# Regrouping the value products and by-query products in the attention loop of a small vision tower

**Profile.** How to read it: one execution, slowest core, us unless ns; L and a number is a source line. 1 busy time by engine, 2 the same in 40 slices (tenths; PEclk the granted TensorE clock), 3 DMA queues, 4 the chain that set the end, 5 groups by cost and what they waited for, 6 DMA issues and landing times.

```text
span 575.4 us, 12945 instructions
## 1 busy us (share of the span) xinstructions
PE 532.8 (93%) x4230; PEld 183.5 (32%) x4234; DVE 459.9 (80%) x542; ACT 354.0 (62%) x624; POOL 80.0 (14%) x180
## 2 busy tenths in 40 slices
PE   7979998665999999999999999999998988999996
PEld 5232333131233333333333333333332532232221
DVE  2646596979799999999999999999999466775653
ACT  1000122231788888888898988889897455445442
POOL 9600110111301010010100001010001340210100
PEclk9968999955899999999999999999999789999999
DMA  7900078393122323232222323232243000100000
GB/s 273 233 13 1 1 213 227 117 241 110 40 73 82 81 79 80 58 89 71 82 78 71 83 59 88 72 83 77 70 131 94 12 9 12 41 0 20 18 19 18
DMA packets 51095, 46.33 MB, mean 81 GB/s; under 512 B 26265, under 2 KB 39034, under 8 KB 51066
## 3 DMA queue, kind: packets, MB, share of 16 engines
q1 hardware_dynamic: 51066, 45.94, 29.1%
HBM read 29.75 MB, written 16.17 MB: 80 GB/s over the span
## 4 chain that ended last, share of the span: by engine, by line
PE 68%; DVE 4%; DMA 1%; issue 1%; ACT 1%; SPq 1%; DVEq 0%; ACTq 0%
PE ps L1398 25%; PE ps L1310 13%; PE ps L1383 13%; PE ps L1535 5%; PE ps L1561 5%; PE ps L1415 2%; DVE nmax L868 2%; PE ps L1387 1%; PE ps L1324 1%; PE ps L1548 1%; DVE probs L1142 1%; PE ps L1440 1%; DMA maxima<-max_t 1%; SPq L413 1%; PE ps L1428 0%
## 5 line engine op out<-in xcount | busy, mean ns | idle before, releaser
L724 ACT ACTIVATE probs<-ps 128x512 f32<-128x512 f32 x512 | 278.1, 596 | 65.4 <-PE ps L1383 55.6
L868 DVE TENSOR_REDUCE nmax<-ps 128x1 f32<-128x1024 f32 x256 | 302.0, 1218 | 19.7 <-PE ps L1310 10.3
L1398 PE MATMUL ps<-probs,v_ring 128*32 128x256 f32 x2048 | 166.4, 398 | 0.0
L1310 PE MATMUL ps<-k_ring,q_ring 48*128 48x512 bf16 x512 | 103.3, 400 | 6.6 <-DVE nmax L868 6.6
L1383 PE MATMUL ps<-q_ring,k_ring 51*128 51x512 bf16 x512 | 104.0, 389 | 5.5 <-DMA q_ring<-maxima 1.5
L1310 PEld LDWEIGHTS ps<-k_ring,q_ring 48*128 48x128 bf16 x512 | 24.9, 94 | 113.6 <-issue 99.9
L1398 PEld LDWEIGHTS ps<-probs,v_ring 128*32 128x32 f32 x2048 | 40.7, 108 | 62.6 <-issue 37.7
L1142 DVE TENSOR_TENSOR probs<-probs,ps 128x1024 f32<-128x1024 f32 x32 | 39.0, 1220 | 25.3 <-PE ps L1548 19.9
L743 ACT ACTIVATE probs<-ps,wide_w 128x1024 f32<-128x1024 f32 x32 | 35.3, 1114 | 33.6 <-PE ps L1535 31.5
L889 DVE SCALAR_TENSOR_TENSOR gated<-ps,v_s,gamma_sb 128x1024 f32<-128x1024 f32 x32 | 40.6, 1280 | 15.5 <-PE ps L1232 15.4
L582 POOL TENSOR_TENSOR max_p<-nmax,zeros 128x8 bf16<-128x8 f32 x32 | 6.5, 202 | 284.1 <-DVE nmax L868 260.6
(11 more groups left out here) (162 smaller groups left out, 344.0 us busy)
## 6 DMA issues: line engine op xcount, KB each, us to landing
k_ring<-qk_parts SPq DMA_DIRECT2D x64, 96.0 KB, 2.4
q_ring<-qk_parts SPq DMA_DIRECT2D x64, 96.0 KB, 2.3
gamma_sb<-gamma_t SPq DMA_DIRECT2D x4, 1024.0 KB, 10.5
v_padded<-v_pad SPq DMA_DIRECT2D x4, 1024.0 KB, 4.8
v_ring<-v_padded SPq DMA_DIRECT2D x32, 128.0 KB, 3.2
outputs<-o_t SPq DMA_DIRECT2D x32, 128.0 KB
qk_parts<-qk_h SPq DMA_DIRECT2D x8, 384.0 KB, 4.3
x_ring<-bias_parts SPq DMA_DIRECT2D x32, 96.0 KB, 3.1
```

Source lines behind the costliest of these rows:

```text
L724: A.activation(probs[:, s % 4, HALF * j:HALF * (j + 1)], ps[:, key_bank(s, j), :], ACT.Exp).then_inc(exp_done[j], 1)
L868: V.tensor_reduce(nmax[:, par, s:s + 1], ps[:, bank:bank + 2, :].rearrange("p a n -> p (a n)"), AX, ALU.max, negate=True).then_inc(s1_redu ...
L1310: return mm(ps[:, bank + j, :], q_ring[rows, u, P * s:P * (s + 1)], k_ring[rows, u, HALF * j:HALF * (j + 1)], start=True, stop=(s > 0 or j ...
L1398: last = mm(ps[VC * j:VC * (j + 1), PVB, 0:2 * P], v_ring[:, u, m, :], probs[:, m % 4, 2 * P * j:2 * P * (j + 1)], start=(m == 0), stop=(m ...
```

**Old kernel.**

| what | before |
|---|---|
| median time of 3 runs | 575.17 us (571.95 to 579.97) |
| profiled execution, span | 575.4 us |
| TensorE (PE) busy | 532.8 us, 93% |
| VectorE (DVE) busy | 459.9 us, 80% |
| ScalarE (ACT) busy | 354.0 us, 62% |
| values products (L1398) | 2048 instructions, 166.4 us busy |
| by-query products (L1310) | 512 instructions, 103.3 us busy |
| by-key products (L1383) | 512 instructions, 104.0 us busy |
| exponentials (L724) | 512 instructions, 278.1 us busy |
| row maxima (L868) | 256 instructions, 302.0 us busy |

**Task.**

```python
def _L0_attn_ref(x, qkv_w, qkv_b, proj_w, proj_b, rpb_table):
    Bw, Nw, Cd = x.shape
    nh = rpb_table.shape[1]
    dh = Cd // nh
    scale = dh ** (-0.5)
    qkv = (x @ qkv_w + qkv_b).reshape(Bw, Nw, 3, nh, dh)
    q, k, v = (qkv[:, :, 0], qkv[:, :, 1], qkv[:, :, 2])
    attn = jnp.einsum('bnhd,bmhd->bhnm', q * scale, k)
    ...
    attn = jax.nn.softmax(attn + bias[None], axis=-1)
    out = jnp.einsum('bhnm,bmhd->bnhd', attn, v).reshape(Bw, Nw, Cd)
    return out @ proj_w + proj_b
```

**Modification.** In each step the by-query products move ahead of the values. The values products of tiles s-2 and s-1 are both issued in the even steps s = 2, 4 and 6, and those of the last two tiles of a head in step 0 of the next head. Odd steps issue no values product.

```diff
                         elif not end:
                             scores_by_key(0, v, 0)
-                        if s == 0 and not start:
-                            values(it, g - 1, NT - 2, (u - 1) % RING)
-                        if s == 1 and not start:
-                            values(it, g - 1, NT - 1, (u - 1) % RING)
-                        if s > 1:
-                            values(it, g, s - 2, u)
                         if ahead:
                             scores_upper(g + 2, s, (u + 2) % RING)
                             scores_lower(g + 2, s, (u + 2) % RING)
+                        if s == 0 and not start:
+                            values(it, g - 1, NT - 2, (u - 1) % RING)
+                            values(it, g - 1, NT - 1, (u - 1) % RING)
+                        if s > 0 and s % 2 == 0:
+                            values(it, g, s - 2, u)
+                            values(it, g, s - 1, u)
                         for stage, b in WITHIN.get((u, s), []) if last else []:
                             stage(b)
```

**Predicted.** TensorE and ScalarE, tied by the second by-key half's single bank, bound the attention loop; pairs of 2.65 to 2.8 us against 2.3 add 34 to 56 us over some 31 heads: 612 us, 8 in 10 between 592 and 627.

**Outcome.** Run time went up by 6.6%.

| | before | after |
|---|---|---|
| median of 4 runs | 575.14 us (571.95 to 579.97) | 615.48 us (609.76 to 616.57) |
| ratio after to before | | 1.0663, 95% interval 1.0583 to 1.0743 |
| profiled execution: time, span | span 575.4 us | 616.57 us, 614.8 us |
| one head of the loop, mean of 27 (output copies, L713) | 10.10 us | 11.48 us |
| TensorE, VectorE, ScalarE busy in 200 to 440 us | 236.95, 227.41, 212.45 us | 193.17, 205.63, 184.88 us |

The kernel became slower by 40.3 us. The output copies of the same 27 heads span 154.98 to 427.55 us before and 152.56 to 462.52 us after, so those heads account for 37.4 us. All three engines are idler in the loop, at a granted TensorE clock of 1.00 before and after. The change adds no instruction to a head, and TensorE's busy time for one fell from about 10.0 to 9.2 us (236.95 of 240 us at 10.10 us a head, 193.17 at 11.48).

A forecast was written before the change was run, and what follows sets the result against it.

The forecast's parts named there:

- one loop of 2.65 to 2.8 us: Attention loop, a pair of steps: ScalarE's fourth exponential starts at 2.1 to 2.25 us, plus 0.57, against 2.3 before.
- wait gap 0.10: Issue gap, about 0.10 us, counted ahead of TensorE's even step in the pair of steps.
- TensorE's even step 1.55 to 1.72: By-key 0.26, by-query 0.32 and two values of 0.57 in a row: 1.72 us, or about 1.55 with fewer switches.
- from a by-key product to its exponential 0.43: By-key products start 0.43 us ahead of the ScalarE exponential that they release (325.73 to 326.16).
- exponential 0.57: The 0.57 us of an exponential on ScalarE, added to 2.1 to 2.25 us for a pair of steps.
- A saving by fewer switches between kinds of product: TensorE's even step might take about 1.55 us, not 1.72, if fewer switches between kinds of product save something.
- The two bias corners of a head: Small products adding bias to score products, in two even steps of a head: 0.27 us each, paid before too.
- the output copy was to fill part of the wait: The output copy partly fills one of a head's four pairs, so the lower half of 34 to 56 us is likelier.
- ScalarE's own pace: ScalarE runs ten exponentials in 5.70 us, 1.14 us for a step's two, so it has not much to lend.
- The sum over the heads: A head takes 11.1 to 11.8 us against about 10; over some 31 heads 34 to 56 us more.
- The other side: TensorE alone sets the pace, saving over 0.1 us a step, ScalarE's wait hidden: about 560 us; faster given 0.05.

**Why the prediction held, and which of its steps did not.**

The main cause of the loss is the pairing of the values products, through the one PSUM bank that the second halves of the by-key products share. With two values products in a row in each even step, the odd step's by-key product is issued late; ScalarE waits for it, and TensorE then waits for ScalarE's exponential before the next even step. A pair of steps becomes a loop of both engines of 2.71 us in place of 2.3, and a head 11.48 us in place of 10.10. Pairing alone took 612.81 us, nearly as long as with the whole change (615.48). The by-query products ahead of the values, without pairing, took 578.13 us against 572.85. With the values paired and the by-query products moved into the odd steps, the kernel took 582.63 us. With half of the by-query work left out the changed kernel still took 612.44 us; with that and a second bank for the second by-key halves, so that TensorE need not wait for each of their exponentials, 544.89 us.

- The forecast was 612 us, between 592 and 627, from one loop of 2.65 to 2.8 us: wait gap 0.10, TensorE's even step 1.55 to 1.72, from a by-key product to its exponential 0.43, exponential 0.57. The chain gives 0.14 + (0.39 + 0.22 + 1.00) + 0.37 + 0.59 = 2.71 us. The mechanism is the one named. That the sum comes so near is in part luck: the gap and the exponential were 0.04 and 0.02 us too short, the way from by-key product to exponential 0.06 us too long. The 0.10 was also read from a gap between two groups of products on TensorE, and the 0.57 is a time from start to start; the loop has the gap behind an exponential and the whole of that exponential.
- A saving by fewer switches between kinds of product was left open, between 1.72 and 1.55 us for the even step; no row was given for the 1.55. TensorE's part is 1.61 us, so there is a saving: two values in a row took 1.00 us where two single ones had taken 2 x 0.57, and by-query products right behind by-key ones 0.22 where they had taken 0.32. Against it, a by-key product that starts after a wait took 0.39 where it had taken 0.26. The Trainium skill, in TensorEngine Tiling (Array Packing), section Key Properties, says that changing the tiling mode drains TensorE. The drop from 1.14 to 1.00 us fits that, since a values product runs in tiles of 32 columns (128*32 in its row) and the by-key and by-query products do not (51*128 and 48*128), but no run here takes the switch by itself.
- The two bias corners of a head (three small products each, in two of its even steps) were priced at 0.27 us each. The by-key corner cost 0.37 (a pair of 3.08 us), as the by-query products behind it went back to 0.32; the by-query corner cost 0.27 (2.98 us). That is 0.64 us in place of 0.54.
- A step that missed: the output copy was to fill part of the wait in one of the four pairs and so to make the lower half of the range likelier. It did fill idle time of ScalarE (0.36 us of wait left, against 0.47 in the next pair), but the pair with the copy took 2.71 us like its neighbour, because the loop runs through TensorE and not through ScalarE's other work. It gave nothing. The time did come out in the lower half, but by TensorE's even step of 1.61 us and the 0.37 us behind the by-key product; as far as the forecast leaned on the copy, that was luck.
- A step that missed in size: 0.57 us was taken for ScalarE's own pace, since ten exponentials ran in 5.70 us without a gap before the change. With the second bank and half of the by-query work left out, ScalarE ran eleven in 5.67 us. Before the change it kept step with TensorE, whose step took 1.15 us; it had more to lend than the forecast said, and the loop, not a lack of ScalarE time, made the loss.
- The sum over the heads: 1.38 us times 31 is 43 us. In the two profiles attention, from the first exponential to the last output copy, went from 342.8 to 388.6 us, or 45.8 us more. The spans of these profiles differ by only 39.4 us, because attention began at 134.0 us in place of 140.4, behind a stage that the change does not touch. The median moved by 40.3 us.
- The other side, a faster kernel at about 560 us, needed TensorE to save over 0.1 us a step while ScalarE's wait stayed hidden. (Over 0.1 us in each of 8 steps of some 31 heads is 25 us or more, so its own condition gives 550 us or less.) The wait did not stay hidden: 42.2 us of waits for by-key products in 200 us, against 14.9. TensorE's busy time did fall, from about 10.0 to 9.2 us a head, but the time saved was spent waiting for exponentials (39.0 us in 200 us).

**What to carry to other kernels.**

Where two engines take turns on one buffer, look at all the work that the first engine puts between two of its turns: grouping like work can lengthen the wait even where it saves engine time (here 1.00 us for two values in place of 1.14, and 2.71 us for a pair of steps in place of 2.3). Move other work into the step that idles (with the by-query products in the odd steps the paired kernel took 582.63 us), or give it a second buffer (544.89 us in place of 612.44, both with half of the by-query work left out). And an engine without gaps in the trace may be paced by its neighbour; its own pace is seen only where the neighbour runs ahead.

**What the runs showed of the hardware.**

Exponentials of 128x512 last about 0.60 us each, yet can start closer together than that. The timeline of the kernel with the second bank for the second by-key halves has eleven in 5.67 us; less the last one's 0.60 that is 0.51 us from start to start. Before the change the same sum gives (5.70 - 0.60) / 9 = 0.57 us, and in the changed kernel three in a row behind the output copy took 1.58 us, or (1.58 - 0.60) / 2 = 0.49 us from start to start.

```profile
299.55 5.67 ACT L726 ACTIVATE probs<-ps 128x512 f32<-128x512 f32 x11
```

The granted TensorE clock before attention differs between executions of the same code. From 20 to 40 us the profiled execution of the kernel before had 0.81, and that of the changed kernel 1.00, with TensorE busy for 17.91 and 17.88 of the 20 us; from 40 to 60 us it was 0.85 and 1.00, but from 100 to 120 us 0.86 and 0.71. The first exponential came at 140.4 us in the kernel before, and at 134.0 to 135.9 us in four kernels with the same code up to there: the changed one, the two with order or pairing alone, and the one with the by-query products in the odd steps. That is an uncertainty of several microseconds that has nothing to do with the loop; whether the clock makes it was not tried.
